# Work moved between stages of a fused perceiver layer: context squares, keys' copy, one quantisation

## What was changed

ScalarE squares the context rows in the opening, ahead of the second weight's rounding, and no longer in the first cross round. In the opening, the scaling of the weight's rows and its power change places with neighbouring work. TensorE awaits the keys' copy ahead of the first self scores and no longer ahead of the first self round. In the self rounds ScalarE takes the turned ternary chunk out of PSUM ahead of the next weight, and the first two output weights are split one round earlier; the second one's buffer lies elsewhere and is loaded earlier. VectorE quantises chunk 6 behind the last division of the self attention, no longer at the end of the last self round.

```diff
-        onat = [at("onat0", SCR + 16384, [P, KD, P], F32), at("onat1", WB, [P, KD, P], F32)]
+        onat = [at("onat0", SCR + 16384, [P, KD, P], F32), at("onat1", WB + 16384, [P, KD, P], F32)]
...
                 q = lambda *ks: project(u, wt[u], xt, ks, KD)
                 q(0, 1)
+                if not attend:
+                    pe.wait_ge(kdup_in, 16)
                 scores(1, t - 1)
...
-            pe.wait_ge(kdup_in, 16)
             self_round(1, 1, False)
...
                 if b == 1:
-                    sp.wait_ge(w_split, NB + 1)
+                    sp.wait_ge(bias_added, 4)
...
             for c in range(2):
                 load_wf(c)
+            load_out_block(1)
             for t in range(2, NB):
...
-            load_out_block(1)
             load_wf(NB)
...
             kv_weight_high()
             weight_row_squares(0)
             deviations(0, 1)
+            weight_rows_up(0)
             take_projection(0, vT, v_ready)
-            weight_rows_up(0)
...
-            norm(0, (6,))
+            norm(0, (6, 7))
             weight_rows_up(1)
-            norm(0, (7,))
+            row_squares(ctxnat, 0)
             weight_high(1, 0)
             weight_high(1, 1)
...
-                if not attend:
-                    row_squares(ctxnat, 0)
-                    act.wait_ge(wv_in, 16)
                 take_projection(u, qT, q_ready, q_scale[:, t, 1:2])
                 take_projection(1 - u, kT, k_ready)
                 take_values(0)
                 take_projection(u, vT, v_ready)
                 if not attend:
+                    act.wait_ge(wv_in, 16)
                     row_squares(wvnat, NB)
...
                 take_projection(u, qT, q_ready, qkv_scale[:, 1:2], bq[:, par(t)])
-                if t < NB - 2:
-                    natural_high(u, t + (2 * NB + 2))
-                else:
-                    natural_out_high(t + 2 - NB)
-                to_bf16(t)
                 if attend:
                     take_ternary(t - 2)
                 else:
                     banks.skip(1)
+                if t < NB - 2:
+                    natural_high(u, t + (2 * NB + 2))
+                if t in (NB - 3, NB - 2):
+                    natural_out_high(t + 3 - NB)
+                to_bf16(t)
...
             first_stats(1)
+            weight_power(0)
             moments(0, 1)
             inverse(0, 1)
-            weight_power(0)
...
-            norm_low(0, (4, 5))
+            norm_low(0, (4, 5, 6, 7))
             weight_power(1)
-            norm_low(0, (6, 7))
...
                 divide_probs(p, NB - 1)
+                if p == 1:
+                    quantise(NB - 2, 0, True)
                 weight_block(2)
...
                     natural_low(wt[1 - u], wnat, t + 3)
+                else:
+                    natural_out_low(1)
...
-                if t >= NB - 2:
-                    natural_out_low(t + 2 - NB)
-                quantise(t - 1, 1 - u, True)
+                if t == NB - 2:
+                    natural_out_low(0)
+                if t < NB - 1:
+                    quantise(t - 1, 1 - u, True)
```

## The computation

```python
x = x + xattn(layernorm(x), ctx, Wq, Wkv, Wout)      # 16 heads of 64, ctx 256 wide, causal
x = x + attn(layernorm(x), w_qkv, b_qkv, w_fc, b_fc) # 16 query heads, one key head, one value head
x = x + ffn(layernorm(x), W_fc, W_proj)

def ternary_weight(w):                               # groups of 64 along the row
    wb = w.astype(bfloat16).reshape(-1, 64)
    scale = clip(mean(abs(wb)), 1e-08)
    return clip(round(wb / scale), -1, 1) * scale

def ffn(x, W_fc, W_proj):
    h = square(relu(x @ ternary_weight(W_fc).T))
    return (h * rsqrt(mean(h * h) + eps)) @ ternary_weight(W_proj).T
```

## Where the time went without the edit

| | |
|---|---|
| median of 3 runs | 1011.13 us (1009.87 to 1011.34) |
| profiled execution: its own time, its span | 1009.39 us, 1007.4 us |
| PE busy | 983.0 us (98%) |
| DVE busy | 683.0 us (68%) |
| ACT busy | 526.0 us (52%) |
| POOL busy | 264.8 us (26%) |
| chain that ended last | PE 87%, DVE 6%, issue 3%, ACT 2% |
| granted TensorE clock | 9 tenths or more in all 40 slices |

### Its profile

How to read it: one execution, slowest core, us unless ns; L and a number is a source line. 1 busy time by engine, 2 the same in 40 slices (tenths; PEclk the granted TensorE clock), 3 DMA queues, 4 the chain that set the end, 5 groups by cost and what they waited for, 6 DMA issues and landing times.

```text
span 1007.4 us, 20782 instructions
## 1 busy us (share of the span) xinstructions
PE 983.0 (98%) x8826; PEld 699.9 (69%) x8826; DVE 683.0 (68%) x1141; ACT 526.0 (52%) x912; POOL 264.8 (26%) x136
## 2 busy tenths in 40 slices
PE   8799999999999999989999999999999999999998
PEld 7456666688995555578885444444447999999987
DVE  6636555545375699868988999999987664655501
ACT  4587777441133355443236787888787443443410
POOL 2100000000028110101233566566575322222200
PEclk9999999999999999999999999999999999999999
DMA  9335441011120432322424443242426536536431
GB/s 281 137 115 165 161 137 44 31 44 43 61 66 11 147 100 81 105 75 78 133 85 199 136 136 118 102 136 96 135 95 200 188 118 207 179 130 214 139 116 43
DMA packets 67692, 120.63 MB, mean 120 GB/s; under 512 B 5840, under 2 KB 36560, under 8 KB 67472
## 3 DMA queue, kind: packets, MB, share of 16 engines
q1 hardware_dynamic: 67600, 119.30, 36.0%
HBM read 93.85 MB, written 25.17 MB: 118 GB/s over the span
## 4 chain that ended last, share of the span: by engine, by line
PE 87%; DVE 6%; issue 3%; ACT 2%; DMA 1%; POOL 1%; DVEq 0%; SPq 0%; POOLq 0%
PE pj L855 22%; PE pj L804 22%; PE pj L440 20%; PE pj L631 11%; PE tr L407 7%; PE sc L517 2%; PE sc L494 2%; DVE xs L1755 1%; DVE wb L1706 1%; DVE gsum L1703 1%; PE sc L427 1%; POOL xnat L349 1%; DVE stats L1761 1%; DMA xs<-in_x 0%; DMA kT<-kT 0%
## 5 line engine op out<-in xcount | busy, mean ns | idle before, releaser
L855 PE MATMUL pj<-ternP,hsplit 128*128 128x256 bf16 x2048 | 228.1, 273 | 0.0
L372 POOL TENSOR_TENSOR wb<-wb,gscale 128x1024 bf16<-128x1024 bf16 x64 | 124.1, 1939 | 376.0 <-DVE wb L1708 376.0
L855 PEld LDWEIGHTS pj<-ternP,hsplit 128*128 128x128 f16 x2048 | 199.2, 98 | 22.7
L631 PE MATMUL pj<-owt,ot_hi 128*128 128x256 f16 x1024 | 169.8, 273 | 0.5 <-DVE xs L1755 0.5
L804 PE MATMUL pj<-xf_lo,ternP 128*128 128x512 f16 x512 | 154.9, 379 | 0.0
L804 PE MATMUL pj<-xf_hi,ternP 128*128 128x512 f16 x512 | 154.9, 379 | 0.0
L440 PE MATMUL pj<-xt_hi,wboth 128*128 128x512 f16 x512 | 146.7, 380 | 4.2 <-DVE xt_lo L1436 3.2
L631 PE MATMUL pj<-owt,ot_lo 128*128 128x256 f16 x512 | 139.6, 273 | 0.0
L1268 ACT ACTIVATE turned<-tr,up 128x128 bf16<-128x128 bf16 x256 | 69.5, 382 | 100.1 <-PE tr L407 100.1
L1703 DVE TENSOR_REDUCE gsum<-wb 128x16 f32<-128x1024 bf16 x64 | 77.6, 1212 | 47.2 <-ACT wb L1253 47.0
L631 PEld LDWEIGHTS pj<-owt,ot_hi 128*128 128x128 f16 x1024 | 99.2, 98 | 12.6 <-issue 0.6
(11 more groups left out here) (171 smaller groups left out, 1366.4 us busy)
## 6 DMA issues: line engine op xcount, KB each, us to landing
wf<-in_L_ffn_W_fc SPq DMA_DIRECT2D x32, 512.0 KB, 4.0
ternary_kept<-turned SPq DMA_DIRECT2D x64, 256.0 KB, 2.0
ternP<-ternary_kept SPq DMA_DIRECT2D x64, 256.0 KB, 2.9
wf<-in_L_ffn_W_proj SPq DMA_DIRECT2D x32, 512.0 KB, 4.8
scan<-in_L_attn_w_qkv SPq DMA_DIRECT2D x9, 512.0 KB, 5.6
xs<-in_x SPq DMA_DIRECT2D x8, 512.0 KB, 10.5
wnat<-in_L_xattn_Wq SPq DMA_DIRECT2D x8, 512.0 KB, 3.4
scan<-in_L_xattn_Wout SPq DMA_DIRECT2D x8, 512.0 KB, 6.4
```

Source lines behind the costliest of these rows:

```text
L372: nc.gpsimd.tensor_tensor(part, part, gscale[u][:, :].unsqueeze(2).to_broadcast([P, GR, GROUP]), ALU.mult).then_inc(tern_ready, 1)
L631: last = nc.tensor.matmul(part, ot[op][:, k, i * P:(i + 1) * P], owt[pair][:, :, wp, k, :], start=(k == 0 and op == wp and i % 2 == 0), st ...
L855: last = nc.tensor.matmul(pj[s][n][:, (i % 2) * WIDE:(i % 2 + 1) * WIDE], hsplit[:, blk, part, i * P:(i + 1) * P], ternP[c // 2 % 2][:, :, ...
```

## Forecast, written ahead of the run

TensorE, busy 98% of the span, was taken to bound the kernel, so only its waits could shrink. Gains of 2.3 + 0.6 + 1.0 + 2.5 = 6.4 us gave 1004.8 us, between 1002.8 and 1008.3.

## Timing with the edit

Faster: a run takes 0.87% less time than it did.

| | before | after |
|---|---|---|
| median | 1010.5 us (1008.9 to 1011.34) | 1001.38 us (1001.21 to 1002.12) |
| profiled execution: its own time, its span | 1009.39, 1007.4 us | 1001.27, 999.3 us |
| PE busy | 983.0 us | 981.7 us |
| span less PE busy | 24.4 us | 17.6 us |

The ratio is 0.9913, with a 95% interval of 0.9896 to 0.993: the change makes the kernel 0.9% faster. The medians lie 9.1 us apart, the spans of the two profiled executions 8.1 us. The four executions of the kernel before took 1008.9, 1009.87, 1011.13 and 1011.34 us.

A forecast was written before the change was run, and what follows sets the result against it.

The forecast's parts named there:

- opening, reordered, less the new wait: Opening: row scaling leaves the path and the first weight's power comes earlier, against 3.2 us of low-part waits; 0.6 us net.
- the new wait: Opening: the moved squares hold back the next weight's rounding, so TensorE waits about 0.8 us more.
- context squares out of the first cross round: First cross round: squares moved to where ScalarE idles 4.16 us no longer delay the queries; gains 2.3 us.
- keys' copy awaited behind two steps: Ahead of the first self scores: two steps of projection (2.6 us) cover TensorE's wait for the copy; gains 1.0 us.
- end of the self rounds: Turning VectorE's and ScalarE's orders removes TensorE's waits for the mask (1.6 us) and a bank (0.9 us); gains 2.5 us.
- the whole gain reaches the end: All 6.4 us fall ahead of a hidden-layer stage where TensorE works without a break, so they should reach the end.
- The rival for a slower kernel: Opening squares hold the weight's high parts, output steps' loads come late behind the moved quantisation; 1014 us, chance of slower 0.02.

## Looking back

### Why the prediction named the right waits and undercounted them

The kernel is 9.1 us faster in its median (1010.5 to 1001.38), 8.1 us by its profiled executions (spans of 1007.4 and 999.3 us). The cause is that TensorE, busy 98% of the span, no longer stands in four places where it waited for ScalarE, VectorE and a copy, and starts the cross rounds 1.15 us sooner. The gain was forecast with the right sign and the right places, but too small: 6.4 us, for 1004.8 us with a lower bound of 1002.8. Two steps failed, the sizes of the terms and the time from which their sum was taken. By the marks on TensorE:

| term | forecast | measured |
|---|---|---|
| opening, reordered, less the new wait | 0.6 | 0.8 |
| context squares out of the first cross round | 2.3 | 2.5 |
| keys' copy awaited behind two steps | 1.0 | 1.1 |
| end of the self rounds | 2.5 | 3.0 |
| not forecast: the opening's start, the third norm | 0 | 0.3 + 0.3 |
| sum | 6.4 | 8.0 (8.1 unrounded) |

**That the whole gain reaches the end: right.** From the third norm's transposes (517.99 before, 509.91 after) to the last instruction both spans run alike.

**The size of the terms: the first step that failed.** The sum is 1.7 us short. About 0.6 us of that is how a wait was priced. The forecast took each gain from the idle time that the list of waits gives. The start of the same instruction moves by more, each time. Ahead of the values' product the list has 2.29 us, and the distance of the instruction behind the wait to the one before it fell from 2.90 us (63.18 to 66.08) to 0.45 (62.06 to 62.51): 2.45. TensorE's timeline before and, under it, after:

```profile
63.18 0.61 PE L440 MATMUL pj<-ct_hi,kvt_lo 128*128 128x512 f32 x2
66.08 0.74 PE L440 MATMUL pj<-ct_hi,kvt_hi 128*128 128x512 f32 x2 [2.29 <-ACT qT L1093]
```

```profile
62.06 0.62 PE L440 MATMUL pj<-ct_hi,kvt_lo 128*128 128x512 f32 x2
62.51 0.62 PE L440 MATMUL pj<-ct_hi,kvt_hi 128*128 128x512 f32 x2
```

The first row is shown as 0.61 us long, but the next instruction starts 0.45 us after it when nothing holds it. The idle time is counted from the end of that instruction, so the overlap that a wait forbids is left out of it and stands among the busy time, which fell by 1.3 us (983.0 to 981.7) with the work unchanged. The Trainium skill, page "TensorE: Matmul & The Clock Gate", Part 2, step "DRAIN", says that after the last column enters, the results still need time to pass through the array. The rows fit that, with instructions of 0.38 us that follow each other every 0.22 us, but the profile models the ends of matmuls, so they don't measure it. The same difference was 0.17 us at the keys' copy (0.95 listed, 1.12 gained), 0.18 at the bank (0.93, 1.11) and 0.08 at the mask (1.62, 1.70): 0.6 us over the four waits. The rest of the 1.7 us is 0.2 us in the opening, 0.3 us of that execution's start, 0.3 us in the third norm, and 0.3 us between the marks that no row explains.

**The time from which the sum was taken: the second step that failed.** The waits were read from an execution of 1009.39 us, and their sum was taken from the median of three others, 1011.13. The forecast is 3.4 us too high (1004.8 against 1001.38): 1.7 us by the sum and 1.7 us by this base. Either alone would have stayed inside the range, as 1009.39 less 6.4 and 1011.13 less 8.1 both give 1003.0 us. The executions of these kernels fall into two groups by their mean granted clock. The lines below a line of the kernel before ran beside it, the last line beside four executions whose clocks are not on record (number of executions, median in us):

| kernel | clock 0.999 or more | clock 0.996 to 0.998 |
|---|---|---|
| before, first series | 9: 1009.6 | 9: 1011.7 |
| squares moved alone | 5: 1007.2 | none |
| opening's order alone | 2: 1007.7 | 8: 1009.5 |
| quantisation moved alone | 4: 1007.8 | 4: 1009.7 |
| whole change, quantisation put back | 4: 1001.6 | none |
| before, second series | 12: 1008.8 | 6: 1011.2 |
| keys' copy alone | 6: 1008.6 | 4: 1010.2 |
| ScalarE's order in the self rounds alone | none | 9: 1012.4 |
| before, third series | 9: 1009.3 | 6: 1011.0 |
| wait for the queries filled with idle work | 7: 1010.7 | 4: 1013.1 |
| whole change | 3: 1001.3 | 1: 1002.1 |

The kernel before takes 1.7 to 2.4 us more where the clock fell. A mean of 0.998 over 1008 us is, as an estimate from these two numbers, 4 us at half clock, or 2 us of work. Its four executions beside the whole change (1008.9, 1009.87, 1011.13 and 1011.34 us) look like two of each group; the profiled one, a fifth, had full clock. So the 9.1 us between the medians are, as an estimate, the 8.1 us of the marks and 1 us from executions in which the clock fell.

**The opening: right in kind.** A gain of 1.4 us by the order and a loss of 0.8 by the squares had been reckoned. With the order alone TensorE was 1.4 us ahead in the second cross round. Of this 0.9 us is there when GpSimd starts its third normalisation, for which TensorE waits in both kernels; only 0.5 us comes from the waits for the low parts that the forecast named. GpSimd's row before and, under it, with the order alone:

```profile
31.30 2.37 POOL L349 TENSOR_SCALAR xnat<-xs,negmean,rstd 128x1024 f32<-128x1024 f32 x2 [7.02 <-DVE rstd L1555]
```

```profile
30.38 2.38 POOL L349 TENSOR_SCALAR xnat<-xs,negmean,rstd 128x1024 f32<-128x1024 f32 x2 [5.62 <-DVE rstd L1554]
```

In the changed kernel the new wait cost 0.6 us, as the second of these rows starts 0.81 us behind the first and not 0.22:

```profile
45.69 0.38 PE L440 MATMUL pj<-xt_hi,wboth 128*128 128x512 f16 x1
46.50 0.60 PE L440 MATMUL pj<-xt_hi,wboth 128*128 128x512 f16 x2 [0.43 <-DVE wboth L1435]
```

That leaves 0.8 us net. The loss comes from the two parts together; with the squares alone in the opening there was no such wait, and TensorE was 2.55 us ahead. A further 0.3 us in the changed kernel's opening is the course of that execution: two kernels with the same lists up to there stood 0.26 and 0.34 us further back. The third norm's 0.3 us came with the order too: VectorE idles 0.62 us for ScalarE's square root there in the six traces with the old order, and 0.27 us in the three with the new one.

**The end of the self rounds: nearly the right size, wrong in what carries it.** The forecast said that the mask waits because chunk 6 is quantised ahead of it, and that turning that order frees it. Moved alone it does, and gains 1.7 us between the last scores and the value product. The whole change takes that wait away too; the value product before and after it:

```profile
438.42 0.69 PE L517 MATMUL sc<-pT,vself 64*64 64x64 f32 x32 [1.62 <-DVE sm L1591]
```

```profile
430.66 0.69 PE L517 MATMUL sc<-pT,vself 64*64 64x64 f32 x32
```

But with the quantisation put back into the changed kernel there was still no wait, and the median stayed (1001.56 against 1001.38 us). There the two output weights are split a round earlier, VectorE no longer idles for them, and has quantised by 428.2 us, with the mask done at 429.5 and wanted at 430.9. Nor does every part gain by itself: with ScalarE's new order alone the 0.9 us wait for the bank went, those for the mask grew from 1.6 us to 3.7, one of 0.8 us for a weight's split came, the clock fell behind the longest of them, and the kernel was 0.32% slower (0.21 to 0.43%). The quantisation's move alone gains 1.7 of the 3.0 us, yet in the whole change it adds nothing that the times show. So the 3.0 us belong to the set and can't be shared out among its parts.

**The keys' copy: right by the trace, not shown in the times.** Moved behind two steps of projection, its wait is gone and none came at the scores; the stretch was 1.1 us shorter with this part alone. In the median that part alone gave nothing (ratio 0.9995, 0.9985 to 1.0005), and at full clock 0.1 us. The wait varies by the execution: the kernels that kept it show 0.5, 0.8, 1.0, 1.2, 1.2 and 2.2 us.

**The rival for a slower kernel** (squares hold the weight back, loads come late behind the moved quantisation): the first half came true for 0.6 us, the second not at all.

**What stays open.** Which wait lets the clock fall is not shown. Without the 2.3 us wait for the queries the clock fell in 1 of 13 executions (squares alone, whole change, quantisation put back), with it in 46 of 88, and one trace has the fall right behind it, at a cost of some 1.6 us. But with that wait filled with idle work the clock fell in 4 of 11 executions, against 6 of 15 beside it, and the median rose (ratio 1.0016, 1.0004 to 1.0028). Why the third norm's delay follows the opening's order isn't known. The change's early load of the second output weight and the earlier splits weren't tried alone.

### What to carry to other kernels

Subtract a sum that is read from one execution's trace from the time of that execution, or of others with the same granted clock, and not from a median over both kinds: here the two bases lie 1.7 us apart. Price a wait on TensorE by the distance between the starts of the instructions around it, less what that distance is where nothing holds them, and not by the idle time listed: here that is 0.1 to 0.2 us more for each wait. Where two waits follow each other closely, look at the later one first: the earlier cured alone moved its time, and more, into the next, while the later cured alone gained 1.7 us. When two parts of a change free the same engine ahead of the same wait, each can look like the cause; put one back to see whether it is needed.

### What the runs showed of the hardware

TensorE's clock fell to half in the middle of a busy kernel, behind waits of 1.8 to 2.7 us, and not always. Behind a wait of 2.71 us it stood at 0.50 from 441 to 443 us. Behind one of 2.29 us it stood at 0.50 from 67 to 70 us, where pairs of instructions 0.46 us apart otherwise were up to 0.85 us apart. Earlier in that same execution it stood at 0.53 on average from 30 to 33 us, behind a wait of 1.78 us. The kernel before and three others, with the same wait of 2.3 us in their profiles, kept their clock at 1.00 behind it. The Trainium skill, page "TensorE: Matmul & The Clock Gate", Part 1, states two levels, 1.2 GHz when idle and 2.4 GHz when busy, and that how many matmuls run at the lower level differs from run to run of the same kernel. The rows agree with the levels (0.50 and 1.00) and show such a difference inside a kernel as well (the same wait with and without a fall).

What a fall cost hung on what came behind it. The one behind the 2.29 us wait cost 1.6 us, as TensorE had work without a break there. Behind the one that began near 30 us TensorE had to wait for GpSimd anyway, and its next instruction started at 32.54 us, against 32.55 in the kernel before.

The keys' copy, a DMA from one half of a tile to the other, landed 4.1 us after its issue in the kernel before and after 3.6 to 5.4 us over all nine traces, and the time that TensorE waited for it went from 0.5 to 2.2 us between executions of kernels that are alike there.
